# Crop rows loaded last and turned by DMA transposes, off-crop rows staged through a ring, more early products in the chain

### What does this kernel compute?

```python
def reference(x, L0_conv_gamma, L1_conv_w1, L1_conv_b1, L1_conv_w2, L1_conv_b2):
    # layer 0: x + gamma * attention over channels + _gn(x)
    xp = jnp.transpose(_gn(x), (0, 3, 2, 1)); p = xp.reshape(b, c, w * h); q = jnp.swapaxes(p, 1, 2)
    m = jax.nn.softmax(jnp.einsum('bcn,bnd->bcd', p, q), axis=-1)       # (256, 256) from a Gram matrix
    n = jnp.einsum('bnc,bcd->bnd', q, m)                                # pixels x (256, 256)
    x = x + gamma * n_new + xp                                          # in NHWC again
    # layer 1: a channel gate from the covariance of the 48 x 48 crop of _gn(x), (32:80 = centre) by 5 Newton-Schulz steps
    cov = jnp.einsum('bcm,mn,bdn->bcd', xs, I_hat, xs)
    A = cov / normA; ZY = 0.5 * (I3 - A); Y = A @ ZY; Z = ZY
    for _ in range(1, ITER_N - 1):
        ZY = 0.5 * (I3 - Z @ Y); Y = Y @ ZY; Z = ZY @ Z
    y = jnp.mean(0.5 * Y @ (I3 - Z @ Y) * jnp.sqrt(normA), axis=-1)
    y = sigmoid(conv(relu(conv(y, w1, b1)), w2, b2))                    # on 1 x 1 pixels: two 256 x 256 products
    return x + y * _gn(x)
```

### What does the change do?

Crop columns are loaded last. Column groups 20 to 27 of the load order, all of the crop, get f16 slots of their own and are turned by DMA transposes of 512 KB from there into `xs`; the last four groups, now crop too, are still turned by TensorE. Of the 40 off-crop pairs, four are turned by TensorE as f32 and 36 are staged (`S` steps): ScalarE writes the high half, VectorE the low half into a ring of four stages, each of two pairs, and a DMA transpose of 512 KB turns each stage into `xs`. Six more `E` steps stand in the chain (26 instead of 20), so 38 pairs are left for the end instead of 44. VectorE sums 12 groups instead of 15, TensorE the rest. VectorE finishes 8 early pairs instead of 4, spread over the late ones. Both weight matrices are loaded after the crop's transposes, and they and some other tiles share memory with the slots.

```diff
-H_AHEAD, L_AHEAD = 3, 2
+KEEP = 8
 CROP_CHUNKS = list(range(CR0 // CT, (CR0 + CROP) // CT))
 OTHER_CHUNKS = [c for c in range(NT // CT) if c not in CROP_CHUNKS]
 
-CHUNK_ORDER = [0, 5, 1, 6, 2, 7, 3, 8, 4, 9, 11, 10, 12, 13, 14, 15]
+CHUNK_ORDER = OTHER_CHUNKS + CROP_CHUNKS
 GROUP_ORDER = [c * (CT // AG) + i for c in CHUNK_ORDER for i in range(CT // AG)]
 
-LOADS = [(g * AG, AG) for g in GROUP_ORDER[:4]] + [(c * CT, CT) for c in CHUNK_ORDER[2:]]
-LOAD_OF = [0, 1, 2, 3] + [2 + g // 2 for g in range(4, GROUPS)]
-CROP_GROUPS = [g for g in range(GROUPS) if GROUP_ORDER[g] * AG // CT in CROP_CHUNKS]
+ALONE = (0, 1, 2, 3, GROUPS - 2, GROUPS - 1)
+LOADS = [(GROUP_ORDER[g] * AG, AG if g in ALONE else CT) for g in range(GROUPS) if g in ALONE or g % 2 == 0]
+LOAD_OF = [sum(i in ALONE or i % 2 == 0 for i in range(g + 1)) - 1 for g in range(GROUPS)]
+KEPT = range(GROUPS - HL - KEEP, GROUPS - HL)
 
 RING_PAIRS = [GROUP_ORDER[g] * (AG // 2) + i for g in range(GROUPS - HL, GROUPS) for i in range(AG // 2)]
-OTHER_PAIRS = [c * (CT // 2) + i for c in OTHER_CHUNKS for i in range(CT // 2) if c * (CT // 2) + i not in RING_PAIRS]
+OTHER_PAIRS = [c * (CT // 2) + i for c in OTHER_CHUNKS for i in range(CT // 2)]
 CROP_PAIRS = [c * (CT // 2) + i for c in CROP_CHUNKS for i in range(CT // 2)]
-
-
-DVE_SUMS = tuple(g for g in range(GROUPS) if (g * 9) // 16 != (g * 9 + 9) // 16 and g < 28)
+T_PAIRS, STAGED_PAIRS = OTHER_PAIRS[:4], OTHER_PAIRS[4:]
+STAGES = 4
...
+DVE_SUMS = tuple(range(1, 25, 2))
...
-         ("crop", "EEE", CROP_BANKS), ("cov", "EE", TP_BANKS), ("casm", "EE", COV_BANKS), ("norm", "TTT", ROOT_BANKS)]
-CHAIN += [(f"n{i}", "TTT", ROOT_BANKS) for i in range(6)] + [(f"v{i}", "TTE" if i < 3 else "TE", ROOT_BANKS) for i in range(4)]
-CHAIN += [("w1", "EE", ROOT_BANKS), ("w2", "EE", ROOT_BANKS), ("gate", "EE", ROOT_BANKS), ("last", "EE", ROOT_BANKS)]
+         ("crop", "SSEEE", CROP_BANKS), ("cov", "SSSSEE", TP_BANKS), ("casm", "SSSSEE", COV_BANKS), ("norm", "SS", ROOT_BANKS)]
+CHAIN += [(f"n{i}", "SSE", ROOT_BANKS) for i in range(6)] + [(f"v{i}", "SSE", ROOT_BANKS) for i in range(4)]
+CHAIN += [("w1", "SSEE", ROOT_BANKS), ("w2", "SSEE", ROOT_BANKS), ("gate", "EE", ROOT_BANKS), ("last", "EE", ROOT_BANKS)]
...
-EARLY_PAIRS = (RING_PAIRS + OTHER_PAIRS)[:EARLY]
-LATE_PAIRS = CROP_PAIRS + (RING_PAIRS + OTHER_PAIRS)[EARLY:]
+EARLY_PAIRS = (T_PAIRS + CROP_PAIRS)[:EARLY]
+LATE_PAIRS = (T_PAIRS + CROP_PAIRS)[EARLY:] + STAGED_PAIRS
...
-DVE_EARLY = 4
+DVE_EARLY = 8
...
+        kept = sb("kept", [P, KEEP * AG * 2 * C], f16)
+        keep = kept[:, :].rearrange("p (s t c) -> p s t c", s=KEEP, t=AG)
+        stage = kept[:, 0:STAGES * AG * 2 * C].rearrange("p (s q t c) -> p s q t c", s=STAGES, q=AG // 2, t=2)
+        taken = [STAGES * AG * C]
...
         @block.sync
...
+            for gr in KEPT:
+                t0 = GROUP_ORDER[gr] * AG
+                sp.wait_ge(l_done, gr + 1)
+                if gr in DVE_SUMS:
+                    sp.wait_ge(accd_done, DVE_SUMS.index(gr) + 2)
+                sp.dma_start_transpose(xs[:, t0:t0 + AG, :].bitcast(f16).rearrange("p t (b h) -> p (t b) h", h=P),
+                                       half_of(gr).rearrange("p t c -> p (t c)")).then_inc(turned_kept, 16)
+            sp.wait_ge(turned_kept, 16 * KEEP)
+            sp.wait_ge(gram_read, KEPT[-1] + 1)
+            sp.dma_start(w1c, tap1).then_inc(weights_in, 16)
+            sp.dma_start(w2c, tap2).then_inc(weights_in, 16)
+            for s in range(len(STAGED_PAIRS) // 2):
+                t0 = 2 * STAGED_PAIRS[2 * s]
+                sp.wait_ge(sl_done, 2 * s + 2)
+                sp.dma_start_transpose(xs[:, t0:t0 + AG, :].bitcast(f16).rearrange("p t (b h) -> p (t b) h", h=P),
+                                       stage[:, s % STAGES].rearrange("p q t c -> p (q t c)")).then_inc(turned[s % STAGES], 16)
...
         @block.scalar
...
+            def s_step(n, i):
+                t0 = 2 * STAGED_PAIRS[i]
+                if i // 2 >= STAGES:
+                    act.wait_ge(turned[(i // 2) % STAGES], 16 * (i // 2 // STAGES))
+                copy(staged(i)[:, :, 0:C], xs[:, t0:t0 + 2, :]).then_inc(sh_done, 1)
...
-                if gr >= HL:
-                    act.wait_ge(*parts_read(gr - HL))
-                copy(hl[:, gr % HL, :, 0:C], group_x(gr)).then_inc(h_done, 1)
-                crop_t(gr - H_AHEAD)
-            for gr in range(GROUPS - H_AHEAD, GROUPS):
-                crop_t(gr)
+                if gr >= HL and gr not in KEPT:
+                    act.wait_ge(gram_read, ring_before(gr) + 1)
+                copy(half_of(gr)[:, :, 0:C], group_x(gr)).then_inc(h_done, 1)
...
         @block.vector
...
+            def s_step(n, i):
+                t0 = 2 * STAGED_PAIRS[i]
+                dve.wait_ge(sh_done, i + 1)
+                tt(staged(i)[:, :, C:2 * C], xs[:, t0:t0 + 2, :], staged(i)[:, :, 0:C], ALU.subtract).then_inc(sl_done, 1)
...
+                j = i // 4
+                dst = xs[:, 2 * EARLY_PAIRS[min(POOL_EARLY + j, EARLY - 1)]:2 * EARLY_PAIRS[min(POOL_EARLY + j, EARLY - 1)] + 2, :]
+                if i % 4 == 1 and j < DVE_EARLY:
                     tt(dst, dst, both_rows(alpha), ALU.mult).then_inc(scaled_dve, 1)
+                if i % 4 == 3 and j < DVE_EARLY:
+                    dve.wait_ge(scaled_dve, j + 1)
+                    tt(dst, dst, both_rows(beta), ALU.add).then_inc(shifted_dve, 1)
...
         @block.tensor
...
-                if gr in CROP_GROUPS:
-
-                    for j in range(AG // 2):
-                        i = CROP_GROUPS.index(gr) * (AG // 2) + j
-                        if i >= 2:
-                            pe.wait_ge(t16_copied, i - 1)
-                        ps = TP[i % 2][:, :].bitcast(f16)
-                        for b in range(8):
-                            last = nc.tensor.transpose(ps[:, b * P:(b + 1) * P],
-                                                       hl[:, gr % HL, 2 * j + b // 4, (b % 4) * P:(b % 4 + 1) * P], ident16[:, :])
-                        last.then_inc(t16_done, 1)
-                else:
-                    last.then_inc(gram_read if gr + 1 < GROUPS else e["gram"], 1)
+                last.then_inc(gram_read if gr + 1 < GROUPS else e["gram"], 1)
...
+            pe.wait_ge(turned_kept, 16 * KEEP)
+            pe.wait_ge(r_copied, len(RING_PAIRS))
...
-            pe.wait_ge(lT_done, len(OTHER_PAIRS))
             for i, q in enumerate(LATE_PAIRS):
+                if q in STAGED_PAIRS:
+                    s = STAGED_PAIRS.index(q) // 2
+                    pe.wait_ge(turned[s % STAGES], 16 * (s // STAGES + 1))
```

More of the change, by code:

```diff
@@ L66 @@
 CHAIN = [("asm", "RRRRRR", GRAM_BANKS), ("rank", "RRTT", MAX_BANKS), ("max", "TT", MAX_BANKS), ("sw", "E", TP_BANKS),
-         ("crop", "EEE", CROP_BANKS), ("cov", "EE", TP_BANKS), ("casm", "EE", COV_BANKS), ("norm", "TTT", ROOT_BANKS)]
-CHAIN += [(f"n{i}", "TTT", ROOT_BANKS) for i in range(6)] + [(f"v{i}", "TTE" if i < 3 else "TE", ROOT_BANKS) for i in range(4)]
-CHAIN += [("w1", "EE", ROOT_BANKS), ("w2", "EE", ROOT_BANKS), ("gate", "EE", ROOT_BANKS), ("last", "EE", ROOT_BANKS)]
+         ("crop", "SSEEE", CROP_BANKS), ("cov", "SSSSEE", TP_BANKS), ("casm", "SSSSEE", COV_BANKS), ("norm", "SS", ROOT_BANKS)]
+CHAIN += [(f"n{i}", "SSE", ROOT_BANKS) for i in range(6)] + [(f"v{i}", "SSE", ROOT_BANKS) for i in range(4)]
+CHAIN += [("w1", "SSEE", ROOT_BANKS), ("w2", "SSEE", ROOT_BANKS), ("gate", "EE", ROOT_BANKS), ("last", "EE", ROOT_BANKS)]
 def steps_of(chain):
-    n, plan, kinds = 0, {}, {"R": 0, "T": 0, "E": 0}
+    n, plan, kinds = 0, {}, {"R": 0, "T": 0, "E": 0, "S": 0}
     for stage, kinds_here, _ in chain:
@@ L79, in steps_of @@
             n, kinds[kind] = n + 1, kinds[kind] + 1
-    assert kinds["R"] == len(RING_PAIRS) and kinds["T"] == len(OTHER_PAIRS), kinds
+    assert [kinds[k] for k in "RTS"] == [len(RING_PAIRS), len(T_PAIRS), len(STAGED_PAIRS)], kinds
     return plan, kinds["E"]
@@ L92, in banks_of @@
     for stage, _, banks in chain:
-        for n, _, _ in STEPS[stage]:
+        for n, kind, _ in STEPS[stage]:
+            if kind == "S":
+                bank_of.append(None)
+                before.append(None)
+                continue
             bank = min(banks, key=lambda b: used.get(b, -1))
@@ L140, in build, with over @@
         hl = parts[:, 0:HL * AG * 2 * C].rearrange("p (s t c) -> p s t c", s=HL, t=AG)
+        kept = sb("kept", [P, KEEP * AG * 2 * C], f16)
+        keep = kept[:, :].rearrange("p (s t c) -> p s t c", s=KEEP, t=AG)
+        stage = kept[:, 0:STAGES * AG * 2 * C].rearrange("p (s q t c) -> p s q t c", s=STAGES, q=AG // 2, t=2)
+        taken = [STAGES * AG * C]
+        def over(n):
+            words = kept[:, :].bitcast(f32)[:, taken[0]:taken[0] + n]
+            taken[0] += n
+            assert taken[0] <= KEEP * AG * C
+            return words
         ghl = parts[:, :].rearrange("p (k j a c) -> p k j a c", k=KB, j=NJ, a=2)
@@ L152, in build @@
         vecol = sb("vecol", [P, KB])
```

(86 more changed lines are left out.)

### Where does the old version spend its time?

One profiled execution on the slowest core, in us unless ns is written; L12 is line 12 of the kernel. 1 busy time (PEld: TensorE's weight loads), 2 busy tenths in 40 slices (PEclk: granted clock), 3 DMA queues, 4 the chain that ended last, 5 costly groups with the idle time before them and its releaser, 6 DMA issues.

```text
span 238.0 us, 4259 instructions; the slowest of 8 cores (236.1 to 238.0 us)
## 1 busy us (share of the span) xinstructions
PE 222.4 (93%) x1760; PEld 164.8 (69%) x1760; DVE 165.6 (70%) x283; ACT 116.8 (49%) x163; POOL 48.7 (20%) x52
## 2 busy tenths in 40 slices
PE   3698999999999969998999999999999999999994
PEld 3354655655644858533858899999988788888883
DVE  4587988887992896788826688744459984555553
ACT  2569889889871494399903777754340000000000
POOL 2000000000000001100000100000099999995000
PEclk9999999999999997999999999999999999999999
DMA  6999899994000000000000000000003399999965
GB/s 143 284 333 330 309 319 335 358 337 171 3 0 0 0 3 0 0 1 3 0 0 3 0 1 3 0 0 3 0 3 131 123 383 337 341 355 345 353 260 204
DMA packets 8596, 34.36 MB, mean 144 GB/s; under 512 B 1536, under 2 KB 2048, under 8 KB 6784
## 3 DMA queue, kind: packets, MB, share of 16 engines
q1 hardware_dynamic: 7136, 28.84, 35.7%
q10 hardware_dynamic: 1440, 5.24, 6.4%
HBM read 17.30 MB, written 16.78 MB: 143 GB/s over the span
## 4 chain that ended last, share of the span: by engine, by line
PE 48%; DVE 10%; ACT 5%; issue 1%; DVEq 0%
PE TP L787 14%; PE G L787 6%; PE ROW L787 5%; PE X L787 3%; PE G L806 3%; DVE xs L743 2%; PE TP L769 2%; PE X L806 2%; ACT parts L329 2%; PE COL L814 2%; DVE xs L749 2%; ACT g L399 2%; PE MAT L787 2%; PE G L933 2%; DVE xs L745 2%; PE MAT L769 1%
## 5 line engine op out<-in xcount | busy, mean ns | idle before, releaser
L329 ACT ACTIVATE xs<-TP 128x1024 f16<-128x1024 f16 (+2 forms) x56 | 43.7, 812 | 20.8 <-PE TP L787 10.7
L860 PE MATMUL G<-parts 128*128 128x512 f16 x128 | 49.5, 387 | 0.0
L515 DVE TENSOR_TENSOR parts<-xs,parts 128x1024 f16<-128x1024 f32 x32 | 38.6, 1223 | 12.8 <-ACT parts L329 12.6
L861 PE MATMUL G<-parts 128*128 128x384 f16 x128 | 42.3, 331 | 0.0
L329 ACT ACTIVATE parts<-xs 128x1024 f16<-128x1024 f32 x32 | 32.7, 1065 | 10.7 <-DMA xs<-in_x 9.4
L323 POOL TENSOR_TENSOR xs<-xs,alpha 128x512 f32<-128x512 f32 x16 | 22.5, 1408 | 30.7 <-DVE beta L731 30.7
L860 PEld LDWEIGHTS G<-parts 128*128 128x128 f16 x128 | 12.7, 99 | 16.8 <-issue 5.1
L325 POOL TENSOR_TENSOR xs<-xs,beta 128x512 f32<-128x512 f32 x16 | 21.6, 1352 | 1.3
L787 PE MATMUL G<-wf,xs 128*128 128x256 f16 x180 | 21.0, 273 | 0.0
L787 PE MATMUL TP<-wf,xs 128*128 128x256 f16 x168 | 19.5, 273 | 0.2 <-DVE xs L745 0.2
L787 PEld LDWEIGHTS G<-wf,xs 128*128 128x128 f16 x180 | 17.6, 98 | 2.0
(11 more groups left out here) (239 smaller groups left out, 351.5 us busy)
## 6 DMA issues: line engine op xcount, KB each, us to landing
xs<-in_x SPq DMA_DIRECT2D x14, 1024.0 KB, 19.1
out<-xs SPq DMA_DIRECT2D x21, 512.0 KB, 7.9
out<-xs ACTq DMA_DIRECT2D x10, 512.0 KB, 8.1
xs<-in_x SPq DMA_DIRECT2D x4, 512.0 KB, 7.8
out<-xs SPq DMA_DIRECT2D x2, 256.0 KB, 2.0
w1c<-in_L_conv_w SPq DMA_DIRECT2D x1, 256.0 KB, 19.6
w2c<-in_L_conv_w SPq DMA_DIRECT2D x1, 256.0 KB, 20.4
b1c<-in_L_conv_b SPq DMA_DIRECT2D x1, 1.0 KB, 18.8
```

The costliest lines, as they stand in the source:

```text
L329: copy = lambda o, i: nc.scalar.activation(o, i, ACT.Copy)
L515: tt(hl[:, gr % HL, :, C:2 * C], x_g, hl[:, gr % HL, :, 0:C], ALU.subtract).then_inc(l_done, 1)
L860: mm(G0[:, :], h[:, 0:P], h, **io)
L861: last = mm(G1[:, 0:3 * P], h[:, P:C], h[:, P:2 * C], **io)
```

### How long did it take before?

| | |
|---|---|
| median time | 241.31 us |
| profiled execution | 239.76 us, span of the slowest core 238.0 us |
| TensorE matmul busy | 222.4 us, 93% |
| VectorE / ScalarE / GpSimd busy | 165.6 / 116.8 / 48.7 us |
| HBM read / written | 17.30 / 16.78 MB |
| VectorE column sums during the load, 128 x 1024 f32 | 15 of 1219 ns |
| GpSimd scaling / shift of a pair | 1408 / 1352 ns |
| granted TensorE clock, mean | 0.993 |

### What happened to the run time?

Change in run time: -4.8%.

The changed kernel takes 229.0 us (median of 11 runs) against 240.21 us for the kernel before in the same session. The ratio is 0.9516, with a 95% interval of 0.9477 to 0.9556: 4.8% faster. The forecast was 224 us, with a range of 216 to 238.

A forecast was written before the change was run, and what follows sets the result against it. TensorE was taken to bound the load, the chain from the square root's products on, and the last stretch. Terms -11 - 4.4 + 3 - 7 = -19.4, plus 2 us for DMA transpose waits, gave 224 us, range 216 to 238.

The forecast's parts named there:

- Load: Ahead of the chain: TensorE sets the time; without the crop transposes the Gram matrix can end near 66 us, 11 us earlier.
- The eight crop transposes by DMA: Between last load and crop's first product: eight must pass; 2 us added for waits on these and 18 more.
- the 3.5 us which the forecast said the plan can bear: DMA transposes of 512 KB: the plan can bear about 3.5 us each; no row prices one.
- the 6 us of its slower case: DMA transposes: a turn takes 6 us, the eight end at 105 instead of 85, time 247 us; slower given 0.09.
- Ten f32 transposes without a substitute: Chain, ahead of and between the vector steps: ten f32 transposes go without a substitute, 4.4 us less.
- Eight stagings ahead of the square root: Before the first square-root operands: eight stagings on ScalarE and VectorE, 5 us in all, some 3 us exposed.
- 18 transposes for 6 products in the square root: Chain: 18 f32 transposes of 0.44 us make way for 6 products of 1.31 us, even.
- The last stretch: End: 38 pairs instead of 44 save 7.9 us; stores need 48.4 us against TensorE's 49.8, so 7 us counted.
- in the last stretch TensorE is the limit: Last stretch: TensorE, busy 10.00 of 10 us, bounds it at 1.31 us a pair.

### Why was the prediction right in direction and range, and 5 us too low?

The forecast was 224 us; the kernel takes 229.0, against 240.2 before (ratio 0.9516, 0.9477 to 0.9556). The main cause of the gain is the 12.9 us of crop transposes that TensorE no longer does while the image is loaded. With 192 such transposes put back into the changed kernel, and nothing else, it took 238.4 us: 9.4 of the 11.2 us were gone, and the first group statistic started at 82.2 us, where it had been at 81.1 before and at 71.6 after the change.

- **Load, forecast 11 us, measured 9.6.** TensorE was the limit there, and its work became the gain almost in full. The forecast took off the transposes' busy time, 12.9 us, less 1.2 for the added sums. That term was sized too high: a batch of 16 transposes was busy for 1.06 us, but the next product started 0.89 us after it did. Up to the first group statistic TensorE's busy time fell by 10.2 us (74.4 to 64.2), and its idle time rose by 0.7 (6.7 to 7.4).
- **The eight crop transposes by DMA, forecast 2 us of waits for all transposes, measured none that showed.** The last of the eight landed at 77.4 us, and the crop's first product started at 86.9. Later ScalarE waited 3.2 to 5.1 us in all for a free stage, yet TensorE was busy without a gap from 130 to 160 us. A turn of 512 KB in a full queue costs 2.5 us: 524,288 bytes at the 211 GB/s of the window from 125 to 130 us. That was within the 3.5 us which the forecast said the plan can bear, and far from the 6 us of its slower case. The Trainium skill's page "DMA: Bandwidth & Descriptors", section "Latency and other measured facts", gives an effective 261 GB/s for DMA transposes with a non-contiguous middle dimension, and about 350 to 400 for contiguous ones; here it was 211, and the measurement decides.
- **Ten f32 transposes without a substitute, forecast 4.4 us, measured 3.0** between the first vector step and the gate's row. Seven of the ten stood there, 7 x 0.44 = 3.1 us. The three ahead of the square root gave nothing, because TensorE had come to wait there.
- **Eight stagings ahead of the square root, forecast 3 us, measured 5.2: the term that was most too small.** The operands came 2.9 us late, as said. The step that was missing is what an idle TensorE does to itself: after a gap of 4.75 us its granted clock was 0.50, the eight first products took 3.77 us instead of 1.97, and 2.3 us more went. With ScalarE and VectorE making only 8 of the 256 channels of these stagings the gap was 1.7 us, the clock stayed full, and the products took 1.97 us on all cores, with DMA transposes in flight as before. The Trainium skill's page "TensorE: Matmul & The Clock Gate", Part 1, says that activity lifts this throttle and that it returns when the engine idles; the clock of 0.50 behind the 4.75 us gap agrees.
- **18 transposes for 6 products in the square root, forecast even.** That stands: apart from the clock its length did not change. The six products were also counted as 7.9 us less at the end. With them taken out of the square root and put back at the end the time rose by 4.6 us. On the four cores whose clock stayed full, the square root and the vector steps were then 2.2 to 2.5 us shorter and the last stretch 4.0 to 5.1 us longer; the other four had their clock below full for a part of the time between 140 and 160 us, the slowest at 0.50 for 15 us. So with a full clock the six products gain about 2 us; that the falling clock explains the rest is argued, not tested.
- **The last stretch, forecast 7 us, measured 4.9** (61.9 us from the first late product to the end before, 56.9 after, as 238.0 - 176.1 and 226.4 - 169.5). The arithmetic gave 8.8 us: from the first late product to the last VectorE addition it took 59.5 us before and 50.7 after. The forecast left about 1 us of its 7.9 for the stores, and that was the mis-sized part: they ended 6.3 us behind the last addition instead of 2.4. The step "in the last stretch TensorE is the limit" held before the change and not after it. With 16.6 us of TensorE work taken out of the late products the kernel took 229.2 us, the same: VectorE stayed at 10.00 of 10 us and GpSimd at 9.7, the last addition came 1.1 us sooner and the last store no sooner, 56.7 us behind the first late product on the median core of both. The change gave VectorE four more early pairs and GpSimd two. So TensorE (38 x 1.31 = 49.8 us), VectorE (38 additions of 0.68 us and 16 passes of 1.53, 50.3 us) and GpSimd (18 pairs of 1386 + 1533 ns, 52.5 us) ended together, with the stores behind them. With 3.5 MB of stores left out the time fell by 2.2 us, to 226.8, and with six early pairs fewer for VectorE and GpSimd to finish the stores ended 2.5 us behind. How much of the 6.3 us is bytes and how much is that the last pairs come at once stays open.
- **Not forecast: the start of the late products, 0.7 us.** The last staging of VectorE took 1.76 us beside GpSimd instead of 0.68. So VectorE began the low half of the last matrix 0.4 us after its operands stood there, where it had begun at once before, and that operation took 1.75 us instead of 1.42.

The terms of the forecast sum to 17.4 us with the 2 us for waits, the measured ones to 11.6. The difference is 1.4 (load), 1.4 (transposes), 2.2 (stagings and clock), 2.1 (last stretch) and 0.7 (start of the late products), less the 2 us of waits that did not show; they add up to 5.8. That the waits were counted in brought the forecast 2 us nearer by luck.

### What carries over to other kernels?

Work taken off an engine is worth its time only in the stage where that engine ends the wait: here 12.9 us in the load gave 9.6, while 16.6 us in the last stretch gave nothing. Work put on another engine must be checked against the shortest dependent stretch that it stands in, and a gap that it opens on TensorE should be priced with the half clock behind it, as here it cost 2.9 us of waiting and 2.3 us of slow products. When several engines are balanced, look at the second and third before counting the first one's saving: with the stagings of both engines cut short the kernel took 227.3 us and not the 223 to 224 expected, and ScalarE waited 8.7 to 10.2 us for the ring of DMA transposes.

### What did the runs show of the hardware that was not expected?

- DMA transposes from SBUF to SBUF of 512 KB moved 211 GB/s from 125 to 130 us, 2.5 us each; in the chain they landed 4.2 to 7.3 us after issue. With both engines' stagings cut short they landed 2.7 us apart on average from 127 to 167 us (core 0), and ScalarE waited for them: there the ring of four stages was near its limit.
- TensorE's clock behind its wait for the first product of the square root: a wait of 0.41 us (the kernel before) and of 1.73 us (the changed kernel with both engines' stagings cut short) left it full on all eight cores, 2.00 us (VectorE's stagings alone cut short) lowered it on six of eight, 4.75 us (the changed kernel) halved it on all. Behind the same gap of 2.00 us two cores kept the full clock and four took 3.50 to 3.66 us for products that take 1.97 at the full clock, so the gap alone did not decide it.
- On the slowest core of the kernel without early products in the square root, the clock stayed at 0.50 from 145 to 160 us, though TensorE was busy all 15 us there.
- VectorE was slower beside GpSimd on f32 operands in SBUF: a staging subtraction took 0.68 us alone and the one beside GpSimd 1.76 us. Its additions from PSUM took 0.68 us beside GpSimd too. The Trainium skill's "GPSIMD Engine Reference", section "Specifications", says that they share their SBUF interfaces and contend when VectorE has two SBUF inputs; these two rows agree.
